# Experts chosen for nine token tiles in a gap of VectorE, and two down tiles of the first batch moved behind the last expert

## The edit

Four things are changed.

1. The choice of experts is done in two parts. `select` and `shares_of` take a range of token tiles. `route_first` treats the first nine between `fin` and `final_a` of batch 3, with a sigmoid of their scores on ACT after `key2`. The other seven follow in `part2_dve`. The ranks are counted after the third `up`, not after the sixth, and the shares stand ahead of the row numbers.
2. `down` of batch 0 computes two of its four output tiles (`HELD` = 2). The hidden tiles of batch 0 are stored to DRAM (`hs_dram`) in four parts. After ACT has copied W1 for the last item, SP loads the two columns of down weights (1 MB) and the hidden tiles (2 MB, in two halves) into space that W1 has left. PE computes the two tiles behind the last `m2`, and DVE adds them (`held`).
3. The 12 matmuls that nobody reads, and the wait ahead of them, are gone.
4. SP loads five token tiles of `parts` ahead instead of six, and the next only after the two held tiles (`kept_mm`). `reached` paces the scatter by other numbers.

```diff
@@ part2_sp
+            for n in range(KS // 2):
+                sp.wait_ge(S['up_ready'], n + 1)
+                sp.dma_start(hs_dram[2 * n:2 * n + 2].rearrange("k p t -> p k t"), HS[:, 2 * n:2 * n + 2]).then_inc(hs_stored[n], 16)
+
             sp.wait_ge(S['routed'], 2)
...
+            sp.wait_ge(S['w1_copied'], NP)
+            for n in range(KS // 2):
+                sp.wait_ge(hs_stored[n], 16)
+            sp.dma_start(HELD_W, down[:, :, HELD * P:]).then_inc(S['kept_loaded'], 16)
+            half = KS // 2
+            for h in range(2):
+                of = slice(h * half, (h + 1) * half)
+                sp.dma_start(HELD_HS[:, of], hs_dram[of].rearrange("k p t -> p k t")).then_inc(held_in[h], 16)
+
             sp.wait_ge(S['m2_mm'], NP)
             for q in range(4):
                 sp.wait_ge(y_sent[q], 32 * (NP // 4))
-            AWAY = 6
             for g in range(AWAY):
                 load_parts(g)
             for g in range(NT):
+                if g == 0:
+                    sp.wait_ge(S['kept_mm'], HELD)
                 if g + AWAY < NT:
                     load_parts(g + AWAY)
...
-            first = len(order) // 6
-            done = order[:first + (len(order) - first - 10) * g // groups]
+            opening = LAG
+            done = order[:opening + (len(order) - opening - 14) * g // groups]
...
-                for m in range(K):
+                for m in range(tiles(b)):
...
-                pe.wait_ge(S['selected'], 1)
+                pe.wait_ge(S['selected'], 2)
...
-                if of == 'up' and n == 5:
+                if of == 'up' and n == 2:
                     ranks()
...
+            pe.wait_ge(S['kept_loaded'], 16)
+            for m in range(HELD):
+                for k in range(KS):
+                    if m == 0 and k % (KS // 2) == 0:
+                        pe.wait_ge(held_in[k // (KS // 2)], 16)
+                    ins = pe.matmul(bank(HELD_BANK[m]), HELD_W[:, k, m * P:(m + 1) * P], HELD_HS[:, k],
+                                    start=(k == 0), stop=(k == KS - 1))
+                ins.then_inc(S['kept_mm'], 1)
             pe.wait_ge(S['fc2_loaded'], 16)
-            pe.wait_ge(y_sent[(NP - 1) % 4], 32 * (NP // 4))
-            for n in range(3 * TT):
-                pe.matmul(bank(0)[:, n % TT * P:(n % TT + 1) * P], ones, ones, start=True, stop=True)
...
+                    if b == 1 and m % 2 == 0:
+                        act.wait_ge(hs_stored[m // 2], 16)
...
+        def route_first(dve, step):
+
+            routing_constants(dve, step)
+            step.wait()
+            dve.wait_ge(S['sig_ready'], 1)
+            dve.wait_ge(S['bias_loaded'], 16)
+            select(dve, step, slice(0, AHEAD), first)
+            dve.wait_ge(S['selected'], 1)
+            shares_of(dve, step, slice(0, AHEAD), first)
...
             rows(dve, range(AHEAD, NT))
+            dve.wait_ge(S['sig_ready'], 2)
+            select(dve, step, slice(AHEAD, NT), late)
...
+            held(0)
             for g in range(NT):
                 combine(g)
+                if g == 1:
+                    held(1)
                 if g >= 2:
                     out(g - 2)
```

More of the change, by code:

```diff
@@ L236, in build @@
         y_sent = [sem(f"y_sent{q}") for q in range(4)]
+        held_in = [sem(f"held_in{h}") for h in range(2)]
+        hs_stored = [sem(f"hs_stored{n}") for n in range(KS // 2)]
         parts_loaded = [sem(f"parts_loaded{g}") for g in range(B * TT)]
@@ L300, in build @@
         assert top[0] <= end2
+        HELD = K // 2
+        AWAY = 5
+        top[0] = kept + AWAY * TOPK * LAT
+        HELD_W = place(KS, HELD * P)
+        HELD_HS = place(KS, T)
+        assert top[0] <= kept + E * KL * INTER
+        top[0] = end2
         top[0] = end2
@@ L486, in build, with tiles, tiles_ahead @@
         LAG = KS - 2
+        HELD_BANK = (0, 5)
+        def tiles(b):
+            return K - HELD if b == 0 else K
+        def tiles_ahead(b):
+            return sum(tiles(a) for a in range(b))
         def stream():
@@ new lines, in shares_of, with did @@
+        def shares_of(dve, step, tiles, v):
+            def did(ins):
+                step.did(ins)
+                step.wait()
+            n = tiles.stop - tiles.start
+            TOTt = v['TOT'][:, slice(0, n) if v is first else tiles]
+            did(dve.tensor_tensor(CW[:, tiles], SEL[:, tiles], SC[:, tiles], ALU.mult))
+            did(dve.tensor_reduce(TOTt, CW[:, tiles], AX.X, ALU.add))
+            did(dve.reciprocal(TOTt, TOTt))
+            did(dve.tensor_scalar(TOTt, TOTt, ROUTED_SCALE, None, ALU.mult))
+            did(dve.tensor_tensor(CW[:, tiles], CW[:, tiles], TOTt.rearrange("p (n o) -> p n o", o=1).to_broadcast([P, n, E]), ALU.mult))
@@ L754, in part2_dve @@
             dve.memset(MANY, 1.0)
             did(dve.memset(RM2, 1.0))
[L756 to L763, removed]
-            bias = BIAS.rearrange("p (o e) -> p o e", o=1).to_broadcast([P, NT, E])
-            did(dve.tensor_tensor(SB, SC, bias, ALU.add))
-            groups = SB.rearrange("p n (g e) -> p (n g) e", g=G)
@@ L767, in part2_dve @@
-            for j in range(NT * G):
-                ins = dve.max(M8[:, j], groups[:, j])
-            did(ins)
-            did(dve.tensor_tensor(GS.rearrange("p n g -> p (n g)"), M8[:, :, 0], M8[:, :, 1], ALU.add))
-            own = GS.rearrange("p n (g o) -> p n g o", o=1).to_broadcast([P, NT, G, G])
-            other = GS.rearrange("p n (o g) -> p n o g", o=1).to_broadcast([P, NT, G, G])
-            dve.tensor_tensor(RK, other, own, ALU.is_gt)
-            did(dve.tensor_tensor(RE, other, own, ALU.is_equal))
@@ L916, in down_tile @@
         def down_tile(dve, b, m):
-            n = K * b + m
-            dve.wait_ge(S['down_mm'], n + 1)
+            dve.wait_ge(S['down_mm'], tiles_ahead(b) + m + 1)
             dve.tensor_tensor(XN[:, b, m], XN[:, b, m], bank(DOWN_BANK[b][m]), ALU.add).then_inc(S['down_evac'], 1)
         def down(dve, b):
-            for m in range(K):
+            for m in range(tiles(b)):
                 down_tile(dve, b, m)
@@ L1273, in _ @@
                 key2(B - 1, m)
+            act.activation(SC[:, 0:AHEAD], SC[:, 0:AHEAD], ACT.Sigmoid).then_inc(S['sig_ready'], 1)
             for m in range(K):
@@ L1637, in _ @@
             fin(final_item)
+            route_first(dve, step)
             for m in range(K):
```

141 lines of the change are left out of this document (94 added, 47 removed).

## The program it belongs to

```
x    = gate by a bidirectional decay scan over fside, layer norm, r/k/v mixing, output projection, second mixing
xs   = sigmoid(x) * (bidirectional scan) * scale           # the tokens that the last stage reads
# last stage: mixture of experts over all 2048 tokens
score  = sigmoid(xs @ gate_w.T);  choose = score + gate_bias
groups: 4 groups of 8 experts, the 2 best groups by the sum of their two largest; in them the 8 best experts
share  = score of the 8 / their sum * 2.5
lat    = xs @ fc1_w.T                                       # 256 wide
routed = sum over the 8 experts of share * relu2(lat @ w1[e].T) @ w2[e].T
out    = x + routed @ fc2_w.T + relu2(xs @ shared_up_w.T) @ shared_down_w.T
```

## The kernel as it stood

| | |
|---|---|
| median of 3 runs | 1115.81 us (1115.80 to 1115.98) |
| profiled execution | 1116.39 us |
| its span, first to last instruction | 1114.6 us |
| PE busy, records | 1042.7 us (94%), 4070 |
| DVE busy | 725.1 us (65%) |
| ACT busy | 514.0 us (46%) |
| POOL busy | 470.8 us (42%) |
| DMA, mean over the span | 141 GB/s |

### One profiled run, no edit

The page is one execution under the profiler, slowest core; times in us unless marked ns, Lnnn a source line. Parts: engine busy times, 40 slices in busy tenths (PEclk is TensorE's granted clock), DMA queues, the critical chain, the costliest instruction groups (busy, mean ns, idle before and its releaser), DMA issues.

```text
span 1114.6 us, 13065 instructions
## 1 busy us (share of the span) xinstructions
PE 1042.7 (94%) x4070; PEld 642.8 (58%) x4071; DVE 725.1 (65%) x1357; ACT 514.0 (46%) x784; POOL 470.8 (42%) x432
## 2 busy tenths in 40 slices
PE   0389999999999999999999999999999999999798
PEld 0244444444444444554644444446999999999787
DVE  8989759999999999860886000004555555555386
ACT  3466445656565655331221111114666666666210
POOL 3525014522452246210008777761666666666500
PEclk9989999999999999999999999999999999999899
DMA  4536024524552301222204685458777766667398
GB/s 143 182 127 190 1 38 148 161 84 107 161 159 92 85 24 57 75 39 75 76 5 156 215 285 194 149 180 195 162 157 154 156 156 157 158 157 157 121 408 296
DMA packets 186322, 157.21 MB, mean 141 GB/s; under 512 B 113825, under 2 KB 159393, under 8 KB 184225
## 3 DMA queue, kind: packets, MB, share of 16 engines
q1 hardware_dynamic: 170336, 113.12, 36.4%
q0 software_dynamic: 15936, 43.53, 12.3%
HBM read 67.09 MB, written 68.55 MB: 122 GB/s over the span
## 4 chain that ended last, share of the span: by engine, by line
PE 75%; DVE 16%; issue 4%; DMA 2%; SPq 1%; ACT 1%; POOL 0%; POOLq 0%; DVEq 0%
PE banks L1650 24%; PE banks L605 13%; PE banks L616 12%; PE banks L570 10%; PE banks L543 10%; PE banks L519 2%; DMA arena<-parts 2%; PE banks L1665 2%; PE banks L676 2%; DVE arena L1416 1%; DVE arena L1425 1%; DVE arena L1303 1%; DVE arena L1314 1%; DVE arena L1305 1%; DVE arena L1452 1%
## 5 line engine op out<-in xcount | busy, mean ns | idle before, releaser
L1650 PE MATMUL banks<-arena 128*128 128x512 f32 x896 | 390.9, 596 | 9.6 <-DVE arena L1370 5.1
L1650 PEld LDWEIGHTS banks<-arena 128*128 128x128 f32 x896 | 171.0, 191 | 226.6 <-issue 216.8
L482 POOL DMA_INDIRECT parts<-arena x160 | 170.9, 1068 | 128.3 <-DVE arena L881 103.2
L474 POOL DMA_INDIRECT slots_in<-arena x128 | 129.1, 1009 | 86.7 <-issue 84.6
L605 PEld LDWEIGHTS banks<-arena 128*128 128x128 f32 x1280 | 155.2, 192 | 6.8 <-issue 1.8
L605 PE MATMUL banks<-arena 128*128 128x128 f32 x1280 | 155.8, 275 | 1.9 <-DVE arena L857 1.9
L616 PE MATMUL banks<-arena 128*128 x640 | 151.1, 380 | 0.0
L881 DVE TENSOR_TENSOR arena<-banks,arena 128x512 f32<-128x512 f32 x80 | 55.3, 692 | 120.2 <-PE banks L616 120.2
L616 PEld LDWEIGHTS banks<-arena 128*128 128x128 f32 x640 | 115.7, 191 | 12.5
L543 PE MATMUL banks<-arena 128*128 128x512 f32 x256 | 114.3, 592 | 0.0
L570 PE MATMUL banks<-arena 128*128 128x512 f32 x256 | 114.1, 592 | 0.0
(11 more groups left out here) (182 smaller groups left out, 1228.7 us busy)
## 6 DMA issues: line engine op xcount, KB each, us to landing
slots_in<-arena SPq DMA_DIRECT2D x20, 1120.0 KB, 6.0
arena<-parts SPq DMA_DIRECT2D x16, 1024.0 KB, 11.6
arena<-fT SPq DMA_DIRECT2D x32, 256.0 KB, 2.8
arena<-w2T SPq DMA_DIRECT2D x4, 2048.0 KB, 13.0
arena<-xT SPq DMA_DIRECT2D x4, 1024.0 KB, 8.4
arena<-xT POOLq DMA_DIRECT2D x4, 1024.0 KB, 9.7
arena<-w1T SPq DMA_DIRECT2D x2, 2048.0 KB, 12.4
out<-arena SPq DMA_DIRECT2D x16, 256.0 KB, 8.3
```

What stands on the lines that cost most here:

```text
L474: pool.indirect_dma_start(rows_in, bass.IndirectOffsetOnAxis(ap=POSU[:, n, j:j + 1], axis=0), XLR[:, n].bitcast(mybir.dt.uint32), None).th ...
L482: pool.indirect_dma_start(parts, bass.IndirectOffsetOnAxis(ap=DESTU[:, g:g + 1], axis=0), YO[:, i % 4, c], None).then_inc(y_sent[i % 4], 16)
L1650: ins = pe.matmul(out, w[:, k, m * P:(m + 1) * P], x[:, k], start=(k == 0), stop=(k == kt - 1))
```

## On the chip

The kernel now needs 1.2% less time.

The changed kernel takes 1102.93 us (median of 4 runs, 1102.66 to 1103.60) where the kernel before takes 1115.88 us beside it (4 runs, 1115.80 to 1115.98). The ratio is 0.9881, with a 95% interval of 0.9869 to 0.9894: 13 us, or 1.2%, faster. The forecast was 1103.8 us in a range of 1101.3 to 1107.5 us. The span of the profiled execution is 1101.8 us against 1114.6 us, 12.8 us less.

The account below looks back on a forecast made before the run. PE was taken to bound the kernel until the experts end, then DMA. Terms −13.7 + 0.7 + 0.5 + 0.5 gave −12.0 us, a span of 1102.6 us and a median of 1103.8 us, range 1101.3 to 1107.5.

Parts of the forecast that it names:

- What bounds: Whole kernel: PE bounds between 543 and 1046 us; from the last scatter on the end is DMA, not PE.
- Two down tiles fewer: Batch 0 `down`: each of eight steps loses two of four matmuls, taking 13.7 us out of the PE stretch.
- Held matmuls: Behind the last expert: 16 matmuls, 13.7 us, fit into PE's wait for `parts` and cost nothing.
- the cover: PE's wait after the last `m2`, 1046.57 to 1061.27 us, 14.7 us, taken to hide the held matmuls.
- Five ahead: SP's queue at the end: one more 256 KB store before the last load of `parts` costs 0.7 us, between 0 and 1.5.
- Held loads against the last scatters: End of the experts: the 3 MB of reloads may delay the last scatter; 0.5 us taken, between 0 and 3.5.
- Routing: DVE before the experts: nine tiles end before `final_a`, seven before the ranks; PE waits 0 to 1 us, taken as 0.
- Handover: Start of the experts: scatters come 2.1 us short of PE's gain; 0.5 us taken, between 0 and 2.7.
- The softening steps: At the handover: the last scatter lands some 1 us later, not 2.1, and first rows were issued before they were needed.
- Sum: Whole span: −13.7 + 0.7 + 0.5 + 0.5 = −12.0 us, from 1114.6 to 1102.6 us.
- The rival in which the scatters stop the gain: At the handover, late routing or slower POOL starts the experts 3 to 6 us late: 1107 to 1109 us; chance 0.13.
- the signs that I had named for being wrong: Ranks wait over 1 us, experts after 756 us, last scatter landing over 5 us after issue, or a final DMA hole.

Follow-up runs that it names:

- e1: The changed kernel with only the split routing and early scatter kept, held tiles undone: 1117.27 us, ratio 1.0007 to the kernel before.
- e6: The changed kernel with fourteen of the sixteen held matmuls left out, the 3 MB of loads kept: 1103.07 us, ratio 0.9886 to the kernel before.
- e4: The changed kernel with loads of `parts` seven ahead, two issued at once after the held tiles: 1102.28 us, ratio 0.9876 to the kernel before.
- e7: The changed kernel with all held matmuls but only 0.6 MB reloaded instead of 3 MB: 1103.25 us, ratio 0.9883 to the kernel before.
- e8: The changed kernel with the scatter paced by the old numbers of `reached`: 1108.17 us, ratio 0.9925 to the kernel before.
- e2: The changed kernel with all 16 tiles routed in one piece and ranks after the sixth `up`: 1113.89 us, ratio 0.9980 to the kernel before.
- e3: The changed kernel with the ranks after the fourth `up` instead of the third: 1102.68 us, ratio 0.9880 to the kernel before.

## Afterwards

### Why the prediction was right, point by point

*What bounds.* Both halves hold. Work taken from PE came out in full (e1 and the changed kernel, 221.85 against 208.11 us), and the end didn't follow PE (e6).

*Two down tiles fewer*, forecast −13.7 us. The steps read 1.72 us, and the first `up` to the first copy is 13.54 us shorter; with the 0.19 us at the ranks that is 13.73.

*Held matmuls*, forecast nothing. Right in the cost, wrong in one step: "ready at 1061.2 us, as the first token tile comes in". I had taken the chain's `parts` load that landed at 1061.27 us for the first; it was the second. DVE began its first `combine` at 1058.80 us. The held matmuls took 13.97 us from 1035.28 us and ended at 1049.25 us, 2.4 us after the first tile was ready (1044.97 + 1.23 + 0.69). It cost nothing because the stage is DMA's; the load queued behind it left no hole (share 1.01). My start of them, 1047.4 us in times of before, was 1.7 us early: 1035.28 + 13.8 = 1049.1. The other end of the cover was wrong too. The chain leaves PE at 1046.57 us, but PE still had eight records of the last `m2` to do, as its rows of before show:

```profile
1044.67 3.62 PE L616 MATMUL banks<-arena 128*128 x16
```

It was free at 1048.29 us, and its first matmul for a token tile came at 1060.80 us. The cover was 12.5 us and not 14.7, shorter than the 13.7 us put into it. That PE's wait came out at 0.78 us, as forecast (0.8), is luck: the loads and PE were both 1.7 us later than I had them.

*Five ahead*, forecast +0.7: the stage grew by 1.0 us, of which e4 gives back 0.55 and the two groups of runs differ by 0.7.

*Held loads against the last scatters*, forecast +0.5 of 0 to 3.5: e7 shows 0. Earlier scatters did land after 5.0 us, but not the last. The low bound was the value.

*Routing*, forecast as hidden: 518.25 us against 518.4 for the first part; PE waited 0.19 us at the ranks, forecast 0 to 1 and taken as 0; first scatter 570.42 us, forecast 570.8.

*Handover*, forecast +0.5 of 0 to 2.7: 0. The softening steps held, the scatters landed 1.0 us later in relation to PE ("some 1 us") and 1.5 us of slack took it. The claim that "the new numbers of reached ask for less than PE has done" is right for the new numbers; e8 shows that the old ones would have cost 5 us, so this line of the change carries more than a third of its gain once the other parts are in, which the forecast mentioned only in passing.

*Sum.* Forecast −12.0 on the span, measured −12.8: two terms of 0.5 us were 0, the store order cost up to 0.3 more and the ranks 0.2, and 0.24 us came from the part ahead of the change, where executions differ by more than that. The rival in which the scatters stop the gain is real as a mechanism: e2 loses 11 us to it and e8 5 us, one for one with the time at which the first rows are issued, beyond 1.5 us of slack, and with a TensorE at the lower clock on top. None of the signs that I had named for being wrong appeared: 0.19 us at the ranks, the experts' first matmul at 752.06 us, 2.4 us for the last scatter, no hole in the DMA share, 3.21 us a turn at the end.

### What to carry to other kernels

When two chains meet at one point, cut both, and price the slack between them from the trace: how long a load takes to land, and how long before its use it is issued. A half change measured alone (0 and 2 us here) says little about the pair (13 us). And in a stage whose DMA engines are full, look at which bytes pass before the last load that somebody waits for: loads first and stores behind them were worth 4 us here (2.5 us of the stage in the kernel before), more than anything done to the matmuls of that stage.

### What the hardware showed that I had not expected

- POOL pauses ahead of the 114th of the 128 scatters, in all thirteen kernels: 3.30 to 3.32 us in eleven of them, 3.45 in e8, and 7.42 in e2. Before, in the changed kernel, in e3 and in e4 the DMA share was 0.12 in the pause, in e8 it was 0.74, and in e2 it was 1.04 with W1 loads. That fits a wait for scatters still under way to drain (they land in 2.4 us alone and 5.7 us in that window), but no run tested it; what stays open is why it comes at this one.
- The ninth scatter takes 5.1 us instead of 0.97 in every kernel but e8, beside DVE's comparison of 5120 elements (5.52 us), while the reduction behind it (5.49 us) stretches none. It isn't its place in the order: in e8 the ninth takes 0.97 us and the third, which is the one beside the comparison there, 6.28 us. In before, changed and e8 the stretched one ends 0.85 us after the comparison does.
- The reload of 3 MB doubled the landing time of scatters beside it, 5.0 against 2.4 us, and yet cost nothing.
